# Attention max pass: diagonal blocks of a head share one bank and one mask product

**Profile.** The page is one execution under the profiler, slowest core; times in us unless marked ns, Lnnn a source line. Parts: engine busy times, 40 slices in busy tenths (PEclk is TensorE's granted clock), DMA queues, the critical chain, the costliest instruction groups (busy, mean ns, idle before and its releaser), DMA issues.

```text
span 1717.0 us, 29434 instructions
## 1 busy us (share of the span) xinstructions
PE 1423.4 (83%) x8928; PEld 976.3 (57%) x8928; DVE 1170.5 (68%) x2995; ACT 697.1 (41%) x1396; POOL 546.3 (32%) x903
## 2 busy tenths in 40 slices
PE   6687979797979797979797979797978675999997
PEld 3364646464646464646464646464646453788886
DVE  3465767676867676768686868686858474777776
ACT  2143535353535353535353535253525343333331
POOL 4223334343434343434343424242434133100000
PEclk7688988898989898989798989798979786999999
DMA  1425251515251515152515152515151521122211
GB/s 29 126 67 139 73 153 49 155 58 149 66 152 59 152 59 153 56 152 65 154 56 154 58 150 64 153 55 153 62 151 56 152 69 43 23 61 60 53 46 51
DMA packets 140615, 160.45 MB, mean 93 GB/s; under 512 B 31856, under 2 KB 74064, under 8 KB 140560
## 3 DMA queue, kind: packets, MB, share of 16 engines
q1 hardware_dynamic: 140560, 159.76, 33.6%
HBM read 19.73 MB, written 13.11 MB: 19 GB/s over the span
## 4 chain that ended last, share of the span: by engine, by line
PE 33%; SPq 19%; issue 16%; POOL 10%; DVE 10%; DMA 7%; ACT 4%; POOLq 0%; DVEq 0%; ACTq 0%
SPq L419 18%; PE psum L1076 4%; PE psum L1039 4%; DMA qs<-lo 4%; PE psum L1059 4%; PE psum L1161 4%; DMA qs<-rows 3%; POOL probs L553 2%; PE psum L1025 2%; POOL feat L537 2%; PE psum L1122 2%; ACT probs L664 2%; PE psum L1124 2%; PE psum L1123 2%; PE psum L1041 2%
## 5 line engine op out<-in xcount | busy, mean ns | idle before, releaser
L795 DVE TENSOR_REDUCE nm<-psum 128x1 f32<-128x512 f32 (+2 forms) x768 | 356.7, 503 | 225.9 <-PE psum L1041 224.5
L664 ACT ACTIVATE probs<-psum 128x512 f32<-128x512 f32 x640 | 369.6, 597 | 300.5 <-PE psum L1059 291.8
L1039 PE MATMUL psum<-ks,qs 120*128 120x512 f32 (+3 forms) x1024 | 350.9, 387 | 104.6 <-DMA qs<-lo 73.7
L1059 PE MATMUL psum<-qs,ks 122*128 122x512 f32 (+3 forms) x1024 | 343.7, 398 | 68.8 <-DMA qs<-rows 65.7
L1039 PEld LDWEIGHTS psum<-ks,qs 120*128 120x128 f32 x1024 | 219.9, 215 | 119.1 <-issue 110.5
L1059 PEld LDWEIGHTS psum<-qs,ks 122*128 122x128 f32 x1024 | 182.2, 209 | 110.5 <-issue 82.4
L1041 PE MATMUL psum<-maskb,identb 128*128 128x128 bf16 x1024 | 241.6, 246 | 0.0
L1076 PE MATMUL psum<-probs,va 128*32 128x512 f32 (+3 forms) x2048 | 182.0, 503 | 3.6 <-POOL probs L553 3.1
L553 POOL TENSOR_SCALAR_AFFINE_SELECT probs<-probs 128x256 f32<-128x256 f32 (+1 forms) x384 | 176.4, 492 | 0.1
L1041 PEld LDWEIGHTS psum<-maskb,identb 128*128 128x128 bf16 x1024 | 106.9, 104 | 120.9 <-issue 89.5
L548 POOL TENSOR_TENSOR tick<-mhalf 128x1 f32<-128x1 f32 x128 | 25.9, 202 | 369.6 <-ACT probs L664 369.4
(11 more groups left out here) (140 smaller groups left out, 2267.6 us busy)
## 6 DMA issues: line engine op xcount, KB each, us to landing
ks<-hi SPq DMA_DIRECT2D x224, 160.0 KB
qs<-hi SPq DMA_DIRECT2D x224, 160.0 KB
ks<-lo SPq DMA_DIRECT2D x112, 160.0 KB
qs<-lo SPq DMA_DIRECT2D x112, 160.0 KB
ks<-hi SPq DMA_DIRECT2D x64, 80.0 KB
qs<-hi SPq DMA_DIRECT2D x64, 80.0 KB
xn<-in_x SPq DMA_DIRECT2D x16, 256.0 KB, 5.1
xr<-in_x SPq DMA_DIRECT2D x16, 256.0 KB, 4.9
```

Of the source, the lines that this page charges most:

```text
L664: act.activation(probs[:, (u // 2) % 2, PS * (u % 2) + k, :], psum[:, 4 + m % 2, :], ACT.Exp, scale=SCALE).then_inc(s_exp, 1)
L795: a = dve.tensor_reduce(nm[:, g % 2, qt, h:h + 1], psum[:, MAX_BANKS[m % 3], c0:c0 + (qt + 1) * P], AX.X, ALU.max, negate=True)
L1039: pe.matmul(dst, qs[0:3 * FD, 2 * u + i, qt * P:qt * P + P], ks[0:3 * FD, 2 * u + i, 0:w], start=True, stop=False)
L1059: a = pe.matmul(psum[:, 4 + m % 2, c0:c0 + w], ks[0:3 * FD + 2, h, kt * P:kt * P + P], qs[0:3 * FD + 2, h, kt * P:T], start=True, stop=True)
```

**Starting point.**

| what | value |
|---|---|
| time, median of 2 runs | 1724.48 us (1716.44 to 1732.52) |
| the profiled execution: time, span | 1718.67 us, 1717.0 us |
| TensorE (PE) busy | 1423.4 us, 83% |
| weight loads (PEld) busy | 976.3 us, 57% |
| VectorE (DVE) busy | 1170.5 us, 68% |
| ScalarE (ACT) busy | 697.1 us, 41% |
| GpSimd (POOL) busy | 546.3 us, 32% |
| mean granted TensorE clock | 0.879 |
| chain that ended last | PE 33%, SyncE's queue 19%, issue 16%, POOL 10%, DVE 10%, DMA 7% |

**Task.**

```python
scores = jnp.einsum('bhqd,bhkd->bhqk', q, k) * scale
causal = jnp.tril(jnp.ones((Tx, Tx), dtype=bool))
scores = jnp.where(causal[None, None], scores, jnp.float32(-jnp.inf))
attn = jax.nn.softmax(scores, axis=-1)
out = jnp.einsum('bhqk,bhkd->bhqd', attn, v)
```

**Patch.** A max step is now a list of (head, query tile, first key, keys, column in the bank). Steps 0 and 1 of a pair each hold the four 128x128 diagonal blocks of one head: one 512-column mask product writes the bank, four products add to it. Steps 2 to 4 hold what lies left of the diagonal blocks, without a mask. The two partial maxima (nm, nmd) are combined into nmf by a VectorE minimum ("fold"). One transpose of 16 columns instead of four of 4 turns the maxima, so that the copy, the subtraction and the DMA work on 16 partitions x 128 instead of 4 x 512. The copy, the subtraction and the DMA ("split_rows") stand 3 steps ahead of the group's first exp step, where "rows" stood 4 ahead.

```diff
-MAX_STEPS = (((0, 3, 0),), ((0, 2, 0), (0, 0, 384)), ((1, 3, 0),), ((1, 2, 0), (1, 0, 384)),
-             ((0, 1, 0), (1, 1, 256)))
+MAX_STEPS = (tuple((0, qt, qt * P, P, qt * P) for qt in range(NT)), tuple((1, qt, qt * P, P, qt * P) for qt in range(NT)),
+             ((0, 3, 0, 3 * P, 0), (0, 1, 0, P, 3 * P)), ((1, 3, 0, 3 * P, 0), (1, 1, 0, P, 3 * P)),
+             ((0, 2, 0, 2 * P, 0), (1, 2, 0, 2 * P, 2 * P)))
+DIAGONAL = 2
 ROWS_LEAD = 4
+ROWS_COPY = 3
...
-        put((2 * PS * g - ROWS_LEAD) % SB, "rows", 0 if g else 1, g, 0)
+        for n, lead in enumerate((ROWS_LEAD, ROWS_LEAD, ROWS_COPY)):
+            put((2 * PS * g - lead) % SB, ("fold", "rows", "split_rows")[n], 0 if g else 1, g, 0)
...
-        maskb = sb("maskb", [P, P], bf16)
+        maskb = sb("maskb", [P, NT, P], bf16)
...
-        rows = sb("rows", [HG, 1, 2, T], f32r)
+        nmd = sb("nmd", [P, 2, HG, NT])
+        nmf = sb("nmf", [P, 2, HG, NT])
+        rows = sb("rows", [HG * NT, 2, P], f32r)
...
-                            sp.dma_start(qs[3 * FD + n:3 * FD + n + 1, HG * u:HG * u + HG, :].bitcast(f32),
-                                         rows[:, 0, n, :].bitcast(f32)).then_inc(s_row[u], 16)
+                            row = qs[3 * FD + n:3 * FD + n + 1, HG * u:HG * u + HG, :].bitcast(f32)
+                            sp.dma_start(row.rearrange("o h (t p) -> o (h t) p", p=P),
+                                         rows[:, n, :].bitcast(f32)).then_inc(s_row[u], 16)
...
-                        act.activation(rows[:, 0, 0, :], psum[0:HG, 7, :], ACT.Copy).then_inc(s_mh, 1)
+                        act.activation(rows[:, 0, :], psum[0:HG * NT, 7, 0:P], ACT.Copy).then_inc(s_mh, 1)
...
+                        scores = psum[:, MAX_BANKS[m % 3], :]
+                        if k < DIAGONAL:
+                            a = dve.tensor_reduce(nmd[:, g % 2, 2 * (u % 2) + k, :], scores.rearrange("p (a c) -> p a c", a=NT),
+                                                  AX.X, ALU.max, negate=True)
...
+                    elif kind == "fold":
+                        after(dve, s_nmt, GROUPS * c + u - 1)
+                        after(dve, s_mxr, SB * c + 2 * PS * (u + 1))
+                        dve.tensor_tensor(nmf[:, u % 2, :, :], nm[:, u % 2, :, :], nmd[:, u % 2, :, :],
+                                          ALU.min).then_inc(s_fold, 1)
...
-                        for i, qt, c0 in MAX_STEPS[k]:
-                            w = (qt + 1) * P
-                            dst = psum[:, MAX_BANKS[m % 3], c0:c0 + w]
-                            pe.matmul(dst, qs[0:3 * FD, 2 * u + i, qt * P:qt * P + P],
-                                      ks[0:3 * FD, 2 * u + i, 0:w], start=True, stop=False)
-                            a = pe.matmul(dst[:, w - P:w], identb[:, :], maskb[:, :], start=False, stop=True)
+                        bank = psum[:, MAX_BANKS[m % 3], :]
+                        if k < DIAGONAL:
+                            pe.matmul(bank, identb[:, :], maskb[:, :, :].rearrange("p n t -> p (n t)"), start=True, stop=False)
+                        for i, qt, k0, w, c0 in MAX_STEPS[k]:
+                            a = pe.matmul(bank[:, c0:c0 + w], qs[0:3 * FD, 2 * u + i, qt * P:qt * P + P],
+                                          ks[0:3 * FD, 2 * u + i, k0:k0 + w], start=k >= DIAGONAL, stop=k >= DIAGONAL or qt == NT - 1)
                         a.then_inc(s_mx, 1)
                     elif kind == "rows":
-                        after(pe, s_mxr, SB * c + 2 * PS * (u + 1))
+                        after(pe, s_fold, GROUPS * c + u + 1)
...
-                        for qt in range(NT):
-                            a = pe.transpose(psum[0:HG, 7, qt * P:qt * P + P], nm[:, u % 2, qt, :], ident[:, :])
-                        a.then_inc(s_nmt, 1)
+                        pe.transpose(psum[0:HG * NT, 7, 0:P], nmf[:, u % 2, :, :].rearrange("p h t -> p (h t)"),
+                                     ident[:, :]).then_inc(s_nmt, 1)
```

More of the change, by code:

```diff
@@ L253, in mla_moe_kernel @@
         probs = sb("probs", [P, 2, 2 * PS, T])
-        nm = sb("nm", [P, 2, NT, HG])
-        rows = sb("rows", [HG, 1, 2, T], f32r)
+        nm = sb("nm", [P, 2, HG, NT])
+        nmd = sb("nmd", [P, 2, HG, NT])
+        nmf = sb("nmf", [P, 2, HG, NT])
+        rows = sb("rows", [HG * NT, 2, P], f32r)
         ot = sb("ot", [P, T])
@@ L304, in mla_moe_kernel @@
         s_mxr = sem("maxima_taken")
+        s_fold = sem("maxima_folded")
         s_nmt = sem("maxima_transposed")
@@ L420, in attend @@
                                          source[part][i * FD:i * FD + FD, f0:f1, :].bitcast(f32)).then_inc(s_stk[n][u], 16)
-                    elif kind == "rows":
+                    elif kind == "split_rows":
                         for n, ready in enumerate((s_mh, s_ml)):
                             after(sp, ready, GROUPS * c + u + 1)
-                            sp.dma_start(qs[3 * FD + n:3 * FD + n + 1, HG * u:HG * u + HG, :].bitcast(f32),
-                                         rows[:, 0, n, :].bitcast(f32)).then_inc(s_row[u], 16)
+                            row = qs[3 * FD + n:3 * FD + n + 1, HG * u:HG * u + HG, :].bitcast(f32)
+                            sp.dma_start(row.rearrange("o h (t p) -> o (h t) p", p=P),
+                                         rows[:, n, :].bitcast(f32)).then_inc(s_row[u], 16)
                     elif kind == "turn_x1":
@@ L503, in _ @@
             pool.memset(identb[:, :], 0.0).then_inc(s_zero, 1)
-            pool.memset(maskb[:, :], 0.0).then_inc(s_zero, 1)
+            pool.memset(maskb[:, :, :], 0.0).then_inc(s_zero, 1)
             pool.memset(lower[:, :, :], 0.0).then_inc(s_zero, 1)
@@ L512, in _ @@
                                    pattern=[[-1, P]], channel_multiplier=1).then_inc(s_const, 1)
-            pool.affine_select(out=maskb[:, :], in_=maskb[:, :], compare_op=ALU.is_ge, fill=HIDDEN, base=0,
-                               pattern=[[-1, P]], channel_multiplier=1).then_inc(s_const, 1)
+            pool.affine_select(out=maskb[:, :, :], in_=maskb[:, :, :], compare_op=ALU.is_ge, fill=HIDDEN, base=0,
+                               pattern=[[0, NT], [-1, P]], channel_multiplier=1).then_inc(s_const, 1)
             pool.affine_select(out=lower[:, :, :], in_=lower[:, :, :], compare_op=ALU.is_ge, fill=1.0, base=0,
@@ L736, in _ @@
         def _(dve):
+            dve.memset(nm[:, :, :, :], -HIDDEN)
             dve.memset(va[:, :, :], 1.0).then_inc(s_const, 1)
@@ L784, in attend @@
                         g = u // 2
-                        if m % (2 * PS) == 0:
-                            after(dve, s_nmt, GROUPS * c + g - 1)
                         after(dve, s_mx, SB * c + m + 1)
-                        if k == PS - 1:
-                            a = dve.tensor_reduce(nm[:, g % 2, 1, 2 * (u % 2):2 * (u % 2) + 2],
-                                                  psum[:, MAX_BANKS[m % 3], :].rearrange("p (a c) -> p a c", a=2), AX.X, ALU.max, negate=True)
+                        scores = psum[:, MAX_BANKS[m % 3], :]
@@ new lines, in attend @@
+                        if k < DIAGONAL:
+                            a = dve.tensor_reduce(nmd[:, g % 2, 2 * (u % 2) + k, :], scores.rearrange("p (a c) -> p a c", a=NT),
+                                                  AX.X, ALU.max, negate=True)
+                        elif k == PS - 1:
+                            a = dve.tensor_reduce(nm[:, g % 2, 2 * (u % 2):2 * (u % 2) + 2, 2],
+                                                  scores.rearrange("p (a c) -> p a c", a=2), AX.X, ALU.max, negate=True)
@@ L792, in attend @@
                         else:
-                            for i, qt, c0 in MAX_STEPS[k]:
+                            for i, qt, _, n, c0 in MAX_STEPS[k]:
                                 h = 2 * (u % 2) + i
-                                a = dve.tensor_reduce(nm[:, g % 2, qt, h:h + 1], psum[:, MAX_BANKS[m % 3], c0:c0 + (qt + 1) * P],
+                                a = dve.tensor_reduce(nm[:, g % 2, h, qt:qt + 1], scores[:, c0:c0 + n],
                                                       AX.X, ALU.max, negate=True)
@@ L797, in attend @@
                         a.then_inc(s_mxr, 1)
-                    elif kind == "rows":
+                    elif kind == "fold":
[3 more added lines that the diff above has]
+                                          ALU.min).then_inc(s_fold, 1)
+                    elif kind == "split_rows":
                         after(dve, s_mh, GROUPS * c + u + 1)
-                        dve.tensor_tensor(rows[:, 0, 1, :], psum[0:HG, 7, :], rows[:, 0, 0, :].bitcast(f32),
+                        dve.tensor_tensor(rows[:, 1, :], psum[0:HG * NT, 7, 0:P], rows[:, 0, :].bitcast(f32),
```

**Outcome.** Slower: a run takes 8.8% more time than it did.

The changed kernel took 1879.24 us (median, 1875.14 to 1883.34) against 1724.48 us before: ratio 1.0883, 95% interval 1.0773 to 1.0992. That is 155 us slower. The prediction was 1755 us, range 1715 to 1800.

A forecast was written before the change was run, and what follows sets the result against it. The prediction took steady batches to alternate between a TensorE-bound half and one paced by SyncE's successive stacking transfers. To 1724 us it added about 15 and about 16 for exposed products and queued rows: 1755 us, range 1715 to 1800.

The forecast's parts named there:

- The queue term: SyncE issues the first group's rows behind three more stack issues, 2.4 us per batch, 34 us at most; 15 to 20 counted.
- since TensorE reaches that point later too: TensorE comes later to the wait for the first group's rows, so 15 to 20 us count instead of 34 at most.
- the fold costs about what the narrower subtraction saves, so nothing there: On VectorE, reductions keep their count and columns and the fold is offset by the narrower subtraction: no change in time.
- save little: The rows' shorter copy, subtraction and transposes sit before SyncE's queue of stack issues and gain little; no size given.
- The product term: On TensorE, six more score products per pair cost 42 to 69 us, fewer transposes return 21; 10 to 24 us exposed.
- the worst case: Products on TensorE (48 us) and SyncE's queue (34 us) both show in full, clock unchanged: near 1800 us.

**Why the prediction was wrong.**

The kernel became 157 us slower than the kernel before (1879.24 against 1721.84 us), where 1755 us and at most 1800 were foretold. The main cause is the place of the row transfers, 3 steps ahead of the exp pass instead of 4. With that alone put back the changed kernel took 1797.71 us, 82 us less; with the old max pass in it, the same step costs 68 us (1830.93 against 1762.47 us). The rest is what the change added beside it: the row transfers as 16 short pieces instead of 4 long ones (33 us), the regrouped products (35 to 48 us), and the new minimum of the two partial maxima (the fold) late in VectorE's order, which cost 7 us alone and 45 to 57 us together with the others.

**The queue term: right mechanism, a quarter of its size.** The prediction said that the rows of a batch's first group would be issued behind one more stack item, 2.4 us per batch, 34 us at most, and counted 15 to 20 of them. This is the step that failed most. From the first stack issue to the rows it took 15.02 us instead of the 12.62 of the same kernel with the transfers 4 steps ahead, so the issue came 2.40 us later. Nothing of it was absorbed, 38 us over 16 batches: the discount "since TensorE reaches that point later too" was wrong, because TensorE's arrival doesn't end this wait. SyncE's chain runs from the exp pass over the stack issues to the rows and back to the exp pass, with no slack. On top came two amounts that weren't in the sum. From their issue to the exp pass it took 6.97 us with 3 steps and 5.79 with 4, with the data of that stack item now ahead of the rows (the counts of the landing below show it). The stage from there to the next stacked parts took 1.40 us longer (68.13 against 66.73), for a reason that wasn't separated. Together 4.99 us per batch, 16 batches, 80 us.

It is the stack item that holds the rows back, and not the copy and subtraction, which also stand a step later. In the changed kernel both were done 2.1 us before SyncE issued the rows (VectorE's subtraction ended at 1036.46), and over ten steady batches the subtraction ended 1.9 us before the issue on average (timeline: start us, us, engine, line, operation):

```profile
1035.45 0.25 ACT L680 ACTIVATE rows<-psum 16x128 fp32r<-16x128 f32 x1
...
1036.19 0.27 DVE L818 TENSOR_TENSOR rows<-psum,rows 16x128 fp32r<-16x128 f32 x1
...
1038.59 1.21 SPq L434 DMA_DIRECT2D qs<-rows  x2
```

**VectorE: "the fold costs about what the narrower subtraction saves, so nothing there" failed.** By busy time it held: 1170.7 us against 1170.5. But the prediction didn't ask where in VectorE's order the fold stands. It is put behind the rotary and feature work of its step, and TensorE waits for it in each of the 64 groups, 132.5 us in all. In the changed kernel (timeline: start us, us, engine, line, operation):

```profile
870.77 0.69 DVE L803 TENSOR_REDUCE nm<-psum 128x2 f32<-128x512 f32 x1
871.93 0.69 DVE L790 TENSOR_TENSOR lo<-psum,hi 120x512 fp32r<-120x512 f32 x1 [0.47 <-ACT hi L666]
872.53 0.67 DVE L814 TENSOR_TENSOR nmf<-nm,nmd 128x16 f32<-128x16 f32 x1
```

The last reduction ends at 871.46, the fold starts at 872.53 behind a feature subtraction, which waited for ScalarE, and TensorE's transpose starts at 873.45 after 3.64 us idle. The Trainium skill, "PSUM — Partial Sum Buffer", section "Engine vs sequencer instructions", calls VectorE's queue strict FIFO (first in, first out); the trace agrees, as the fold starts only after the subtraction ahead of it, 1.07 us after its own input was ready. Put directly behind the max item, the fold gave back 57 us (1822.45 us) with the transfers 3 steps ahead and 45 us with them 4 steps ahead (1752.59 against 1797.71). Yet the same late fold alone in the kernel before cost 7 us (1729.28 us), though TensorE waited 127 us for it: there the waits for the DMAs fell by 78 us. So the late fold costs much only in company of the other parts, and its 132.5 us of waits are not its price.

**The rows' transposes, copy and subtraction: "save little" had the wrong sign.** They are shorter, ScalarE's copy 0.25 us instead of 0.59 and VectorE's subtraction 0.27 instead of 0.67. But the transfers of 16 pieces of 512 bytes were waited for longer than those of 4 pieces of 2 KB: from issue to the exp pass 5.75 us in the changed kernel with the old max pass and the transfers 4 steps ahead, against 3.93 in the kernel before with a late fold. These two kernels differ by the narrow form (and by nm laid out by head, which it needs), and it cost 33 us (1762.47 against 1729.28).

The Trainium skill, "DMA: Bandwidth & Descriptors", section "Why a DMA increments its semaphore by 16 and not by 1", says that a DMA issued by SyncE waits only for the DMA engines that it uses: the largest number up to 16 that divides the slowest dimension of both sides. By that, 4 rows use 4 engines, 16 rows use 16, and a stack part of 40 partitions uses 10. The trace agrees: the semaphore that tells of the landing is counted up 5 times by each wide row transfer (once by the issue and once by each of 4 engines), 16 times by each narrow one and 11 times by each stack transfer. Of the 32 counts of a batch's first two narrow transfers, 12 came within 2.4 us of the first issue, which is two for each of the 6 engines left over by the stack transfers; the other 20 came from 3.5 us on, the last at 5.7 us (means over the steady batches of the changed kernel with the old max pass, 4 steps ahead). The last of the wide form came at 3.9 us. In another group, with no stack data ahead, the last count came after 2.49 us in the narrow form and 2.58 in the wide one. So the narrow transfers are late only where stack data is in flight. The step later shows in the same counts: in the changed kernel the first 12 came within 2.4 us too, and the other 20 between 5.2 and 6.9 us, where with the transfers 4 steps ahead they came between 3.5 and 5.6 us. No run told the number of engines apart from the size of the pieces.

**The product term: the regrouping cost twice what was counted or more, and the short products themselves were the smaller part.** The prediction charged each of six extra short products 0.055 to 0.09 us above its columns, 0.33 us or more per pair, half of it exposed, and counted 10 to 24 us. Putting the old max pass back saved 35 us with the transfers 4 steps ahead (1762.47 against 1797.71) and 48 us with 3 (1830.93 against 1879.24). But at full clock a chain of short products is hardly slower. The kernel before, whole rows (next start 842.08):

```profile
841.75 0.45 PE L1039 MATMUL psum<-ks,qs 120*128 120x512 f32 x1
...
842.04 0.23 PE L1041 MATMUL psum<-maskb,identb 128*128 128x128 bf16 x1
```

and the changed one, a diagonal step and a step without a mask (next starts 838.25 and 839.24):

```profile
837.62 0.39 PE L1056 MATMUL psum<-maskb,identb 128*128 128x512 bf16 x1
837.66 0.75 PE L1058 MATMUL psum<-ks,qs 120*128 120x128 f32 x4
...
838.96 0.45 PE L1058 MATMUL psum<-ks,qs 120*128 120x384 f32 x2
```

A pair's steps take 0.63 + 0.63 + 0.28 + 0.27 + 0.33 = 2.14 us from start to next start, against 0.33 + 0.44 + 0.33 + 0.41 + 0.53 = 2.04 us before. 0.10 us for 128 pairs is 13 us of TensorE, not 42 to 69. Part of the rest goes with the order of the steps. The heavy diagonal steps stand first, where TensorE resumes from the wait for the stacked parts at half clock (1.2 GHz level): a diagonal step took 1.14 us there and the whole-row step of before 0.68:

```profile
1018.28 0.60 PE L1056 MATMUL psum<-maskb,identb 128*128 128x512 bf16 x1 [4.22 <-DMA qs<-lo]
1018.32 1.30 PE L1058 MATMUL psum<-ks,qs 120*128 120x128 f32 x4
1019.42 0.73 PE L1076 MATMUL psum<-qs,ks 122*128 122x512 f32 x1
```

```profile
1002.67 0.79 PE L1039 MATMUL psum<-ks,qs 120*128 120x512 f32 x1 [6.31 <-DMA qs<-lo]
1003.26 0.33 PE L1041 MATMUL psum<-maskb,identb 128*128 128x128 bf16 x1
1003.35 0.78 PE L1059 MATMUL psum<-qs,ks 122*128 122x512 f32 x1
```

SyncE's next stack share is issued 5.34 us after this point instead of 4.65, and that lies on its chain: 0.69 us per batch, 11 us. The other part is in the TensorE-bound stage, from the exp pass to the next stacked parts: 1.12 us (66.73 against 65.61) to 1.95 us (68.13 against 66.18) per batch, 18 to 31 us. What makes it there wasn't separated; the same products with the diagonal steps last in a pair weren't tried.

**The clock was taken as unchanged, in the worst case too.** The mean granted clock fell from 0.879 to 0.842; four steady batches stood at 0.83 instead of 0.89. After the two long waits of a batch TensorE goes on at half clock, so that a wait costs time behind it too. Over ten steady batches the half level stood for 19.0 us of a batch in the kernel before and 32.3 in the changed one. As an estimate, if TensorE was the bound all that time, half of the 13.3 us more is lost, 6.7 of the 10.24 us; it wasn't the bound everywhere, so it is less. Windows of the changed kernel (span, busy PE, PEld, DVE, ACT, POOL, clock, DMA share, GB/s), one behind the wait for the stacked parts (TensorE resumed at 1018.28) and one behind that for the rows (1045.59), with one at full clock between them:

```profile
1018.50:1022.50 4.00, 4.00 (x15) 3.51 (x16) 1.61 (x4) 1.17 (x2) 0.00 (x0) 0.50 0.02 4
1024.00:1030.00 6.00, 5.46 (x53) 3.57 (x53) 3.14 (x7) 2.28 (x4) 2.45 (x4) 1.00 0.48 155
1046.00:1052.00 6.00, 6.00 (x29) 3.05 (x32) 2.99 (x11) 0.60 (x1) 0.00 (x0) 0.50 0.67 153
```

**What stays open.** Why a late fold costs 45 to 57 us beside regrouped products and narrow rows, and 7 us alone, wasn't separated; nor why the TensorE-bound stage is longer with narrow rows (65.61 against 63.98 us). Mean clocks of 0.858 and 0.846 with narrow rows (old products and new ones) against 0.876 with wide ones suggest that the stalls fall where they cost clock, which is argued and not shown. Open too is why the stage from the exp pass on takes 1.40 us longer with the transfers 3 steps ahead. The rows ahead of the stack item in the same step weren't tried.

**What to carry to other kernels.**

Before moving a small transfer in a list that one engine issues in order, look at what stands around its new place: one step later put it behind three large transfers on a chain without slack, and that cost about twice the issue time of those transfers (82 us against 16 times 2.40 us). A new tiny operation is priced by its place in its engine's queue and by who waits for it, not by its duration alone. A total of waits is no price either: 127 us of waiting cost 7 us where the waits for the DMAs shrank by 78 us, so test a wait by moving what ends it.

**What the hardware showed unexpectedly.**

- The same 8 KB to one partition of qs, sent as 16 rows of 512 bytes instead of 4 of 2 KB, were waited for 5.75 us after the issue instead of 3.93 with stack transfers in flight, and landed no later without them (2.49 against 2.58 us).
- Fourteen score products with two 512-column mask products took 2.14 us of TensorE at full clock, eight score products with eight 128-column mask products 2.04 us, for the same 3,584 columns: six more products with weights of their own cost 5% here.
- In four steady batches TensorE's busy time rose by 3% (283.14 to 292.54 us), while the batches took 12% longer (340.1 to 382.3 us) and the granted clock fell from 0.89 to 0.83.
